# Macaron FFN / mLSTM / FFN kernel: cell scores from per-head stacks of 96 rows, and an output gate of two VectorE operations

## What was changed

The high and low parts of q and k go into q_parts and k_parts. SyncE's queue writes both to DRAM and reads them back into k_stack and q_stack of 96 rows: for every head the k stack holds high, low, high, and the q stack high, high, low, 32 rows each. One matmul per head, 96 rows by 128 columns, contracts all three products at once; four of them fill the score bank in place of the three 512-column products. The block-diagonal tiles and the eight ScalarE operations a step that filled them are gone, and k's high and low parts are no longer double-buffered. The output gate is (h - mean) * ogw, and then that * rstd + ogb, each one scalar_tensor_tensor.

```diff
--- before.py
+++ after.py
@@ -561,12 +561,12 @@
         xt_hi, xt_lo = sb("xt_hi", [P, KD, TOK], F32R), sb("xt_lo", [P, KD, TOK], F32R)
         stats, mv, veps, rstd = sb("stats", [P, 2, 6]), sb("mv", [P, 2, 2]), sb("veps", [P, 2]), sb("rstd", [P, 2])
         q_s = sb("q_s", [P, G, TOK])
-        q_hi, q_lo = sb("q_hi", [P, G, TOK], F32R), sb("q_lo", [P, G, TOK], F32R)
-
-        q_bd_hi, q_bd_lo = sb("q_bd_hi", [P, G, 2, HG, C], F32R), sb("q_bd_lo", [P, G, 2, HG, C], F32R)
+        q_parts, k_parts = sb("q_parts", [P, 2, G, TOK], F32R), sb("k_parts", [P, 2, G, TOK], F32R)
+
+        q_stack, k_stack = sb("q_stack", [3 * DK, HG, G, TOK], F32R), sb("k_stack", [3 * DK, HG, G, TOK], F32R)
+        q_scratch, k_scratch = (nc.dram_tensor(f"cell_{k}_scratch", [2, HG * DK, G * TOK], F32, kind="Internal").ap() for k in "qk")
         q_d = sb("q_d", [P, 2, G, TOK])
         k_t = sb("k_t", [P, G, TOK])
-        k_hi, k_lo = sb("k_hi", [P, 2, G, TOK], F32R), sb("k_lo", [P, 2, G, TOK], F32R)
         k_w = sb("k_w", [P, 2, 2, H * DK])
         v1 = sb("v1", [P, 2, 2, H, DV1])
         og = sb("og", [P, D])
@@ -599,8 +599,9 @@
             gates_done tanh_done chain keep_m_done rows_turned cols_done e_cols_done d_written d_wide_loaded e_d_loaded e_d_done
             q_mm q_done q_hi_done q_lo_done k_mm k_done k_hi_done k_lo_done v_mm v_done og_mm og_tanh_done og_done ogw_done kt_mm k_w_done q_d_done
             e_done wt_done s_done a_done n_done den_step h_done c_done keep_c_done keep_c_turned bd_done
-            h_stats_raw h_stats_done h_veps_done h_rstd_done h_norm_done h_scaled_done ho_done
-            hot_mm hot_hi_done hot_lo_done y_mm y_done res_loaded q_bd_done"""
+            h_stats_raw h_stats_done h_veps_done h_rstd_done h_scaled_done ho_done
+            hot_mm hot_hi_done hot_lo_done y_mm y_done res_loaded
+            q_written k_written q_stacked k_stacked"""
         S = {k: sem(k) for k in names.split()}
         ln_loaded = [sem("ln_loaded0"), sem("ln_loaded1")]
         CHAIN = 12
@@ -636,6 +637,25 @@
 
             def load_res(n):
                 sp.dma_start(x_res[:, :, :], part(n, src)).then_inc(S["res_loaded"], 16)
+
+            def write_parts(n, split, parts, scratch, written):
+
+                sp.wait_ge(S[split], n.count(1, 1))
+                sp.dma_start(scratch.rearrange("i p t -> p i t"), as_f32(parts[:, :, :, :]).rearrange("p i g t -> p i (g t)"))\
+                    .then_inc(S[written], 16)
+
+            def read_stack(n, order, stack, scratch, written, stacked):
+
+                sp.wait_ge(S[written], n.count(16, 16))
+                for i, part in enumerate(order):
+                    sp.dma_start(as_f32(stack[i * DK:(i + 1) * DK]).rearrange("p j g t -> p j (g t)"),
+                                 scratch[part].rearrange("(j p) t -> p j t", p=DK)).then_inc(S[stacked], 16)
+
+            def restack(n):
+                write_parts(n, "k_lo_done", k_parts, k_scratch, "k_written")
+                write_parts(n, "q_lo_done", q_parts, q_scratch, "q_written")
+                read_stack(n, (0, 1, 0), k_stack, k_scratch, "k_written", "k_stacked")
+                read_stack(n, (0, 0, 1), q_stack, q_scratch, "q_written", "q_stacked")
 
             def spread_d(n):
                 sp.wait_ge(S["chain"], n.count(CHAIN, D_SUMMED))
@@ -650,6 +670,8 @@
             def step(n, res, ln):
                 if res:
                     spread_d(n + 1)
+                if res:
+                    restack(n + 1)
                 if ln:
                     sp.wait_ge(S["turned"], (n + 1).count(2, 2))
                     load_ln(n + 3)
@@ -663,6 +685,7 @@
             sp.wait_ge(S["turned"], 2)
             load_ln(At(0, 2))
             spread_d(At(0, 0))
+            restack(At(0, 0))
             with sp.Fori(0, NS // 2 - 2) as pair:
                 for u in range(2):
                     step(At(pair, u), True, True)
@@ -754,25 +777,13 @@
 
             def q_round(n):
                 act.wait_ge(S["q_done"], n.count(1, 1))
-                act.wait_ge(S["q_bd_done"], n.count(2 * HG))
-                nc.scalar.activation(q_hi[:, :, :], q_s[:, :, :], ACT.Copy).then_inc(S["q_hi_done"], 1)
-
-            def q_spread(n):
-                act.wait_ge(S["q_hi_done"], n.count(1, 1))
-                act.wait_ge(S["s_done"], n.count(4))
-                for j in range(HG):
-                    nc.scalar.activation(q_bd_hi[:, :, :, j], as_f32(q_hi[:, :, :]).rearrange("p g (c t) -> p g c t", c=2), ACT.Copy,
-                                         scale=head_mask[:, j:j + 1]).then_inc(S["q_bd_done"], 1)
-
-            def q_spread_low(n, heads):
-                act.wait_ge(S["q_lo_done"], n.count(1, 1))
-                for j in heads:
-                    nc.scalar.activation(q_bd_lo[:, :, :, j], as_f32(q_lo[:, :, :]).rearrange("p g (c t) -> p g c t", c=2), ACT.Copy,
-                                         scale=head_mask[:, j:j + 1]).then_inc(S["q_bd_done"], 1)
+                act.wait_ge(S["q_written"], n.count(16))
+                nc.scalar.activation(q_parts[:, 0], q_s[:, :, :], ACT.Copy).then_inc(S["q_hi_done"], 1)
 
             def k_evac(n):
                 act.wait_ge(S["k_mm"], n.count(1, 1))
-                nc.scalar.activation(k_hi[:, n.parity], wb[1][:, :], ACT.Copy).then_inc(S["k_hi_done"], 1)
+                act.wait_ge(S["k_written"], n.count(16))
+                nc.scalar.activation(k_parts[:, 0], wb[1][:, :], ACT.Copy).then_inc(S["k_hi_done"], 1)
                 nc.scalar.activation(k_t[:, :, :], wb[1][:, :], ACT.Copy).then_inc(S["k_done"], 1)
 
             def v_evac(n, c):
@@ -823,14 +834,12 @@
                 e_cols(n)
                 og_evac(n, 0)
                 og_finish(n, 0)
-                q_spread(n)
                 v_evac(n, 1)
                 turn(n + 1)
                 og_evac(n, 1)
                 og_finish(n, 1)
                 e_d_evac(n)
                 gate_tanh(n + 1)
-                q_spread_low(n, range(HG))
                 for i in OUT_PARTS[0:2]:
                     staging.high(act, i)
 
@@ -859,13 +868,9 @@
                     og_evac(n + 1, 0)
                     e_cols(n + 1)
                     og_finish(n + 1, 0)
-                    q_spread(n + 1)
                     v_evac(n + 1, 1)
                     e_d_evac(n + 1)
-                    q_spread_low(n + 1, (0, 1))
                 hot_evac(n, 0)
-                if ahead:
-                    q_spread_low(n + 1, (2, 3))
                 if not ahead:
                     for i in NEXT_PARTS[8:]:
                         staging.high(act, i)
@@ -944,12 +949,12 @@
             def k_low(n):
                 dve.wait_ge(S["k_hi_done"], n.count(1, 1))
                 dve.wait_ge(S["k_done"], n.count(1, 1))
-                nc.vector.tensor_tensor(k_lo[:, n.parity], wb[1][:, :], as_f32(k_hi[:, n.parity]), ALU.subtract)\
+                nc.vector.tensor_tensor(k_parts[:, 1], wb[1][:, :], as_f32(k_parts[:, 0]), ALU.subtract)\
                     .then_inc(S["k_lo_done"], 1)
 
             def q_low(n):
                 dve.wait_ge(S["q_hi_done"], n.count(1, 1))
-                nc.vector.tensor_tensor(q_lo[:, :, :], q_s[:, :, :], as_f32(q_hi[:, :, :]), ALU.subtract).then_inc(S["q_lo_done"], 1)
+                nc.vector.tensor_tensor(q_parts[:, 1], q_s[:, :, :], as_f32(q_parts[:, 0]), ALU.subtract).then_inc(S["q_lo_done"], 1)
 
             def cols_evac(n):
                 dve.wait_ge(S["rows_turned"], n.count(1, 1))
@@ -1027,14 +1032,14 @@
 
             def gated(n, c):
 
+                dve.wait_ge(S["h_stats_done"], n.count(2, c + 1))
+                dve.wait_ge(S["ogw_done"], n.count(4, 2 * c + 2))
+                nc.vector.scalar_tensor_tensor(h[:, :], h[:, :], h_mv[:, 0:1], ogw[:, c], ALU.subtract, ALU.mult)\
+                    .then_inc(S["h_scaled_done"], 1)
+                dve.wait_ge(S["h_scaled_done"], n.count(2, c + 1))
                 dve.wait_ge(S["h_rstd_done"], n.count(2, c + 1))
-                nc.vector.tensor_scalar(h[:, :], h[:, :], h_mv[:, 0:1], h_rstd[:, 0:1], ALU.subtract, ALU.mult)\
-                    .then_inc(S["h_norm_done"], 1)
-                dve.wait_ge(S["h_norm_done"], n.count(2, c + 1))
-                dve.wait_ge(S["ogw_done"], n.count(4, 2 * c + 2))
-                nc.vector.tensor_tensor(h[:, :], h[:, :], ogw[:, c], ALU.mult).then_inc(S["h_scaled_done"], 1)
-                dve.wait_ge(S["h_scaled_done"], n.count(2, c + 1))
-                nc.vector.tensor_tensor(ho[:, :], h[:, :], ogb[:, c], ALU.add).then_inc(S["ho_done"], 1)
+                nc.vector.scalar_tensor_tensor(ho[:, :], h[:, :], h_rstd[:, 0:1], ogb[:, c], ALU.mult, ALU.add)\
+                    .then_inc(S["ho_done"], 1)
 
             def hot_evac(n, c):
                 dve.wait_ge(S["hot_hi_done"], n.count(2, c + 1))
@@ -1205,11 +1210,12 @@
 
             def scores(n, c, g):
                 pe.wait_ge(S["a_done"], n.count(4, 2 * c + g))
```

(9 more changed lines are left out.)

## The computation

```python
x = x + 0.5 * ffn(layernorm(x))              # U1, V1, gelu, U2, V2
x = x + mlstm(layernorm(x))
x = x + 0.5 * ffn(layernorm(x))

# mlstm, for each token in turn
m_new = maximum(f_t + m, i_t)
f_act, i_act = exp(f_t + m - m_new), exp(i_t - m_new)
C = f_act * C + i_act * (k_t[..., :, None] * v_t[..., None, :])
n = f_act * n + i_act * k_t
num, qn = einsum('bhk,bhkv->bhv', qs, C), einsum('bhk,bhk->bh', qs, n)
h_t = num / (maximum(abs(qn), exp(-m_new)) + 1e-06)
# over all tokens
h_norm = (h - mu) * rsqrt(var + 1e-6) * ln_w + ln_b
y = (sigmoid(o_preact) * h_norm) @ Wout.T
```

## Where the time went without the edit

| | before |
|---|---|
| median of 3 runs | 2200.0 us |
| profiled execution, its own time | 2198.09 us |
| its span | 2196.3 us |
| TensorE matmul busy | 2110.7 us (96%) |
| TensorE weight load busy | 1750.5 us (80%) |
| VectorE busy | 1665.8 us (76%) |
| ScalarE busy | 1367.5 us (62%) |
| GpSimd busy | 566.3 us (26%) |
| mean granted TensorE clock | 0.991 |
| DMA moved | 170.70 MB |

### Profiler output for the unedited kernel

How to read it: one execution, slowest core, us unless ns; L and a number is a source line. 1 busy time by engine, 2 the same in 40 slices (tenths; PEclk the granted TensorE clock), 3 DMA queues, 4 the chain that set the end, 5 groups by cost and what they waited for, 6 DMA issues and landing times. The chain is left out here.

```text
span 2196.3 us, 36739 instructions
## 1 busy us (share of the span) xinstructions
PE 2110.7 (96%) x11968; PEld 1750.5 (80%) x11968; DVE 1665.8 (76%) x3223; ACT 1367.5 (62%) x2635; POOL 566.3 (26%) x657
## 2 busy tenths in 40 slices
PE   6999999998999999999999999999996899999998
PEld 4888888876788888888888888888885688888886
DVE  7777777775878787878787878787876777777775
ACT  5877777784555555545455555555553677777776
POOL 3222122211323232323232323232322222222110
PEclk9999999999999999999999999999998999999999
DMA  4211111222222222222222221212122121121111
GB/s 153 91 67 67 62 72 76 78 86 88 82 74 85 75 83 76 82 79 79 79 79 85 73 86 72 92 66 91 67 87 72 68 77 77 76 76 59 67 45 58
DMA packets 57102, 170.70 MB, mean 78 GB/s; under 512 B 6272, under 2 KB 14992, under 8 KB 45024
## 3 DMA queue, kind: packets, MB, share of 16 engines
q1 hardware_dynamic: 51552, 160.26, 20.3%
q10 hardware_dynamic: 5328, 9.52, 1.3%
q0 software_dynamic: 176, 0.34, 0.0%
HBM read 119.50 MB, written 50.59 MB: 77 GB/s over the span
## 5 line engine op out<-in xcount | busy, mean ns | idle before, releaser
L396 DVE TENSOR_TENSOR ffn_h_lo<-ffn_hb,ffn_h_hi 128x512 fp32r<-128x512 f32 x512 | 353.0, 690 | 149.8 <-ACT ffn_h_hi L316 143.7
L312 ACT ACTIVATE ffn_hb<-ffn_hb,w_b 128x512 f32<-128x512 f32 x512 | 339.0, 662 | 85.3 <-PE ffn_hb L431 69.7
L316 ACT ACTIVATE ffn_h_hi<-ffn_hb 128x512 fp32r<-128x512 f32 x512 | 306.3, 598 | 16.2
L807 ACT ACTIVATE cell_wt<-cell_wt,cell_cols 128x128 f32<-128x128 f32 x512 | 159.8, 392 | 116.7 <-DVE cell_wt L975 116.7
L705 POOL TENSOR_TENSOR cell_state_bd<-cell_state,w_head_mask 128x260 f32<-128x260 f32 x128 | 89.8, 722 | 285.7 <-DVE cell_state L1009 282.1
L1144 PE MATMUL cell_wb<-vo_hi,cell_xt_hi 128*128 128x512 f32 x384 | 156.6, 408 | 0.7 <-ACT cell_og L787 0.7
L1145 PE MATMUL cell_wb<-vo_hi,cell_xt_lo 128*128 128x512 f32 x384 | 150.9, 393 | 0.0
L1146 PE MATMUL cell_wb<-vo_lo,cell_xt_hi 128*128 128x512 f32 x384 | 150.5, 392 | 0.0
L982 DVE TENSOR_TENSOR cell_a<-cell_s_b,cell_wt 128x512 f32<-128x512 f32 x128 | 88.6, 692 | 81.3 <-PE cell_s_b L1146 67.0
L276 POOL TENSOR_TENSOR ffn_xb<-x_first,w_b_half 128x512 f32<-128x512 f32 x64 | 86.7, 1383 | 233.4 <-DVE out_buffer L363 224.6
L787 ACT ACTIVATE cell_og<-cell_wb 128x512 f32<-128x512 f32 x32 | 19.2, 599 | 204.9 <-PE cell_wb L1146 204.9
(11 more groups left out here) (200 smaller groups left out, 6103.5 us busy)
## 6 DMA issues: line engine op xcount, KB each, us to landing
cell_d_wide<-cell_d_scratch SPq DMA_DIRECT2D x32, 1024.0 KB, 4.6
x_after_ffn<-out_buffer SPq DMA_DIRECT2D x16, 1024.0 KB, 3.9
x_first<-x_after_ffn SPq DMA_DIRECT2D x32, 512.0 KB, 5.4
out_buffer<-x_after_ffn SPq DMA_DIRECT2D x32, 512.0 KB, 4.0
x_after_cell<-out_buffer SPq DMA_DIRECT2D x32, 512.0 KB, 3.0
out_x<-out_buffer SPq DMA_DIRECT2D x16, 1024.0 KB, 3.9
ffn_x_odd<-in_x SPq DMA_DIRECT2D x8, 1024.0 KB, 4.9
cell_e_d<-cell_d_scratch SPq DMA_DIRECT2D x128, 64.0 KB, 2.0
```

The costliest lines, as they stand in the source:

```text
L312: nc.scalar.activation(bank[:, :], bank[:, :], ACT.Gelu_apprx_tanh, bias=b1[:, j:j + 1]).then_inc(gelu_done, 1)
L316: nc.scalar.activation(h_hi[:, j % RING], bank[:, :], ACT.Copy).then_inc(h_hi_done, 1)
L396: nc.vector.tensor_tensor(h_lo[:, j % RING], h_bank[j % RING][:, :], as_f32(h_hi[:, j % RING]), ALU.subtract)\
L807: last = nc.scalar.activation(wt[:, g, j, c], wt[:, g, j, c], ACT.Exp, bias=cols[:, n.parity, c, r:r + 1])
```

## On the chip

Faster: a run takes 2.6% less time than it did.

The changed kernel takes 2142.32 us (median of 4 runs, 2140.23 to 2142.65) where the kernel before, measured beside it, takes 2199.83 us: a ratio of 0.9737, 95% interval 0.9721 to 0.9754.

What follows compares the result with a forecast made beforehand. The prediction took TensorE's stream and its few waits in the cell phase as the bound. Scores 24 to 32 us plus gate 9 to 14, less 2 to 4 for the first step, gave about 38 us: 2162 us, range 2146 to 2206.

Steps and rivals of the forecast that it cites:

- TensorE sets the pace: Cell phase: TensorE busy 530.6 of 540 us with few waits, so shortening its stream or a wait shortens the kernel.
- The scores: Four 128-column matmuls replace three 512-column products: 0.19 to 0.25 us saved in each of 128 groups, 24 to 32 us.
- The strongest counter-case: Scores: 128-column rounded matmuls run at the unrounded rate, 0.85 us for four, 20 us lost; 2208 us; any slowdown given 0.16.
- The gate: Output gate: two VectorE operations, not three; TensorE's wait for cell_xt_lo shrinks 0.3 to 0.5 us a step, 9 to 14 us.
- the earlier start: Output gate: its first VectorE operation no longer waits for the deviation; part of the gate's 9 to 14 us, not priced separately.
- The restacking: q and k through DRAM: 8 to 10 us of transfers hidden in 18 us; the first step can show 2 to 4 us.

## Looking back

### Why the prediction was wrong: the direction held, the gate's share was three times too small

**Main cause.** The kernel went from 2199.8 to 2142.3 us, and the larger part of that is the output gate, not the scores. With the new gate alone it took 2166.7 us (35.5 us faster than the kernel before beside it), with the stacked scores alone 2177.7 us (24.5 us faster). Together they give 57.5 us, nearly the sum. The gate counted for so much because TensorE waited in several places of every step for one chain of VectorE operations, and because the shorter gate also moved a GpSimd operation that had stretched a tiny VectorE operation of this chain from 0.17 to 0.96 us.

**TensorE sets the pace: right.** It was busy 530.6 of 540 us in the cell. Of the 55.7 us that the cell phase lost, 51.3 are 29 steps whose 1.77 us come from TensorE's stream and its waits; ScalarE's eight masking operations a step counted for nothing. With this load given back to ScalarE the changed kernel took 2144.0 us, its step 34.66 us against 34.67.

**The scores: right in sum, with errors that nearly cancel.** The prediction priced four 128-column matmuls at 0.44 to 0.50 us a group, by a transpose of the same shape, and forecast 24 to 32 us. The undisturbed group took 0.39 us, so three of the four groups of a step saved 0.30 us each, more than the 0.19 to 0.25 forecast. The fourth saved nothing: it takes 0.84 us with the wait behind it in both kernels, as TensorE then waits for ScalarE to empty a bank (into cell_og) that TensorE itself has only just filled. That is 0.91 us a step, of which 0.13 us came back in the projections of q, k and v. The net 0.77 us a step and the 24.5 us measured stand at the lower bound of the forecast, and that they fall inside it is in part luck. The Trainium skill, "TensorE: Matmul & The Clock Gate", section "LDWEIGHTS (loading the stationary operand)", has a weight load cost about its columns over 1.2 in ns, whatever the number of rows, which makes an estimate of 107 ns for 128 columns. The trace agrees to about 5%: the four loads of a group, with 96 rows, start 0.11 us apart (from 1019.16 to the next load at 1019.61).

**The strongest counter-case did not happen.** It had the rounded matmul run four times slower a column when it has only 128 columns, which would have taken 0.85 us a group and ended at 2208 us. At 0.39 us a group, this rate is excluded for this shape.

**The gate: right in kind, wrong in size; this is the step that failed.** The prediction expected 0.3 to 0.5 us a step, 9 to 14 us. Measured were 1.03 us a step and 35.5 us. It went wrong in two places. (The sum itself is also a little off: the middles of its three terms, 28, 11.5 and 3, make 36.5 us and not 38, which changes nothing here.)

First, it counted one wait, the 0.48 us before the gate products, from the matmul row. The weight loads' rows show 0.7 us for that same wait and another 0.34 us before each of the two output turns, filed under "issue" and so passed over. Start to start (from each instruction's start to the next one's), a step of TensorE became shorter by 0.72 us in the turns, 0.22 behind the state products, 0.16 in the output projection and 0.13 in the output gate's projection, and longer by 0.22 us in the gate products: 1.0 us net. What TensorE waits for behind these places is cell_ho, cell_hot_lo or cell_xt_lo, which VectorE makes one after the other in one chain; the 0.22 us that came back are a wait for cell_hot_lo.

Second, it took 0.6 us as what this chain would lose. In the second of a step's two chunks of 128 tokens it lost 1.50 us: 0.82 in the gate's own operations and 0.63 in a VectorE operation that the diff does not touch. The tensor_scalar on cell_den, 128x8, had taken 0.96 us because it ended only when GpSimd's cell_ogw did, at 1033.14 and 1033.12; it needs 0.17 us when undisturbed. Finishing the first chunk's output earlier makes GpSimd start earlier, so the overlap shrinks to 0.33 us. When GpSimd's two products for the first chunk were cut to 8 columns in the kernel before, with the old gate, that alone took the kernel from 2202.0 to 2173.6 us and the step from 36.44 to 35.63, and this operation was the only one of VectorE's to become shorter. How the 35.5 us divide between the two operations saved and this collision is open: the chain became 1.50 us shorter and the step only 1.03, and the new gate was not run without the collision. The Trainium skill, "SBUF — State Buffer", sections "SBUF: two separate sides" and "Who interferes with whom", says that VectorE and GpSimd share a port pair by an exclusive lock held for a whole instruction, and that a tensor_scalar can be one of the operations that ask for it. The two end times, 0.02 us apart, agree.

The prediction also named the earlier start as part of the gate's gain. It was a small part: with the new gate made to wait for the deviation as the old one had, the kernel took 2170.4 us, 3.7 us above the gate alone, and the step 0.06 us more.

**The restacking: hidden, as said; its cost in the first step was not there.** The prediction had 8 to 10 us of transfers hide in 18 us. In the trace it is about 11 us from the end of q's low part (1036.47) to the last landing (about 1047.5), and the next scores start at 1053.97, 6 us later. With the transfers done in the first step only, the kernel took 2143.3 us, step 34.68 us, which cannot be told from the changed kernel. The 2 to 4 us taken off for the first step were wrong: the stretch of the cell phase ahead of the first scores shrank, from 33.8 to 32.0 us, and with the stacked scores and the old gate it was 32.6 us. Which instruction gave that was not tried.

### What to carry to other kernels

Read a saturated TensorE start to start, with the weight loads' waits and the ones called "issue" too: a gap in front of a short matmul can be larger than the matmul's own wait row says (here 0.7 us beside 0.48), and several such gaps can hang on one chain. When the chain to be shortened lies on VectorE, look for small operations in it that take many times their usual time, and see whether they end together with a GpSimd operation; removing that collision alone was worth 28 us here. Work that nobody waits for gives nothing when it goes (here ScalarE's masking, 5.7 us a step), even if the same engine is waited for elsewhere: behind the fourth group of scores TensorE does wait for ScalarE, and that wait took all that the fourth group had saved. So look for the next wait behind each place that is to become shorter.

### What the runs showed of the hardware

- Four rounded float32 matmuls of 96 rows by 128 columns, each with its own weight load, hold TensorE for 0.39 us, and their weight loads start 0.11 us apart, while the same format with 512 columns starts 0.23 us apart.
- A VectorE tensor_scalar of 8 elements a row took 0.96 us beside a GpSimd product of 128x512, and 0.17 us beside one of 128x8. It ended within 0.04 us of the GpSimd operation in both cases where the two overlapped.
- The restacking took the DMA traffic of the stretch from 83 to 161 GB/s and left TensorE's step unchanged (34.67 us with it, 34.68 with the transfers of the first step alone), although single transfers land later: d_wide 5.9 us instead of 4.8, x_first 7.3 instead of 5.5.
